# A graph layer's gathering loop: passes of four groups in place of eight, and the mixer's finish split over two rows of 49 passes

## The edit

The loop body holds one pass of four groups instead of two. The finish of the mixer is spread over two rows of 49 passes: scaling and squares in the first, then one pass with the root and the tanh of all norms, then 49 passes that load the mixer's tile and the input's tile, multiply, add and store the sum. The tail's tile loop no longer has the joining operation, and loads one tile in place of two. GpSimd issues one nop per group ahead of its four indirect DMAs instead of one ahead of each.

```diff
-def ring_steps(eng, finish, *stages):
+def ring_steps(eng, finish, middle, join, *stages):
...
-    def two(j, end):
-        for q in range(2):
-            step(2 * j + q, (j - 1, TP * q) if end else None)
-
-    step(0)
-    step(1)
-    two(1, True)
-    with eng.Fori(2, NT + 1) as j:
-        two(j, True)
-    finish(NT, 0)
-    with eng.Fori(NT + 1, NS // TP // 2) as j:
-        two(j, False)
-    if NS // TP % 2:
-        step(NS // TP - 1)
+    step(0, nothing, 0)
+    step(1, nothing, 0)
+    step(2, finish, 0)
+    with eng.Fori(1, NT) as u:
+        step(u + 2, finish, u)
+    step(NT + 2, middle, 0)
+    step(NT + 3, join, 0)
+    with eng.Fori(1, NT) as u:
+        step(u + (NT + 3), join, u)
+    with eng.Fori(2 * NT + 3, NS // TP) as it:
+        step(it, nothing, 0)
...
@@ sync, gathering loop
+            def join(u, g):
+                if g == 2 and (not isinstance(u, int) or u):
+                    sp.wait_ge(ft, u + NT)
+                    sp.dma_start(e.mix_d[bass.ds((u - 1) * P, P), :], mix_t).then_inc(ft_st, 16)
+                if g == 3 and (not isinstance(u, int) or u < NT):
+                    sp.wait_ge(ft_st, 16 * u + 16 * NT)
+                    sp.wait_ge(ft_sq, NT)
+                    sp.dma_start(mix_t, e.mix_d[bass.ds(u * P, P), :]).then_inc(ft_ld, 16)
+                    sp.dma_start(x_t, io["x"][bass.ds(u * P, P), :]).then_inc(ft_ld, 16)
...
@@ gpsimd, gathering loop
+                pool.nop(nofuse=True)
                 for t in range(TP):
-                    pool.nop(nofuse=True)
                     pool.indirect_dma_start(y[k][:, t], None, e.y_d, bass.IndirectOffsetOnAxis(
                         ap=pay[k][:, t, DST:DST + 1].bitcast(U32), axis=0)).then_inc(y_in[k][t], 16)
...
@@ vector, gathering loop
+            def join(u, g):
+                if g == 2:
+                    dve.wait_ge(gam_v, 7)
+                    dve.wait_ge(ft_ld, 32 * u + (16 * NT + 32))
+                    dve.scalar_tensor_tensor(out=mix_t, in0=mix_t, scalar=col(dl, u), in1=x_t, op0=ALU.mult,
                                              op1=ALU.add).then_inc(ft, 1)
...
@@ scalar, gathering loop
+            def middle(_, g):
+                if g == 0:
+                    act.wait_ge(ft_sq, NT)
+                    act.activation(nf2, nf2, ACT.Sqrt).then_inc(gam_a, 1)
+                if g == 2:
+                    act.wait_ge(gam_v, 4)
+                    act.activation(th, nf2, ACT.Tanh).then_inc(gam_a, 1)
...
@@ tail
-                sp.dma_start(raw(e, i), io["x"][i * P:(i + 1) * P, :]).then_inc(x_ld[i % NX], 16)
-                sp.dma_start(mixed[:, i % NX], e.mix_d[i * P:(i + 1) * P, :]).then_inc(x_ld[i % NX], 16)
+                sp.dma_start(raw(e, i), e.mix_d[i * P:(i + 1) * P, :]).then_inc(x_ld[i % NX], 16)
...
-            def joined(i):
-                dve.wait_ge(x_ld[i % NX], X0 + 32 * (i // NX + 1))
-                dve.scalar_tensor_tensor(out=raw(e, i), in0=mixed[:, i % NX], scalar=col(dl, i), in1=raw(e, i),
-                                         op0=ALU.mult, op1=ALU.add).then_inc(xm, 1)
...
-            tile_steps_unrolled((node, 2), (added, 5), (joined, 4), (inverse, 4), (moments, 7), (stats, 6), (spread, 8), (normed, 9))
+            tile_steps_unrolled((node, 2), (added, 5), (inverse, 4), (moments, 7), (stats, 6), (spread, 8), (normed, 9))
```

More of the change, by code:

```diff
@@ L107, in tile_steps_unrolled, with step @@
                 f(n - lag)
-def ring_steps(eng, finish, *stages):
-    def step(it, end=None):
+def ring_steps(eng, finish, middle, join, *stages):
+    def step(it, hook, u):
         for k in range(TP):
@@ L118, in step @@
                     f(it - 1, k - lag + TP)
-            if end:
-                finish(end[0], end[1] + k)
-    def two(j, end):
-        for q in range(2):
-            step(2 * j + q, (j - 1, TP * q) if end else None)
-    step(0)
-    step(1)
-    two(1, True)
-    with eng.Fori(2, NT + 1) as j:
-        two(j, True)
-    finish(NT, 0)
-    with eng.Fori(NT + 1, NS // TP // 2) as j:
-        two(j, False)
-    if NS // TP % 2:
-        step(NS // TP - 1)
+            hook(u, k)
+    step(0, nothing, 0)
[9 more added lines that the diff above has]
+        step(it, nothing, 0)
     for k in range(max(lag for _, lag in stages)):
@@ L139, in ring_steps, with nothing @@
                 f(NS // TP - 1, k - lag + TP)
+def nothing(*_):
+    pass
 def steps(eng, n, step):
@@ L1209, in phase_gather @@
     io = e.io
-    mix_t, bres = ar.take(D), ar.take(D)
+    mix_t, x_t, bres = ar.take(D), ar.take(D), ar.take(D)
     junk = ar.take(D // 2).bitcast(BF16)
-    nf2, o2, gam = (e.stat[:, k] for k in (3, 9, 10))
+    nf2, o2, gam, dl, th = (e.stat[:, k] for k in (3, 9, 10, 6, 7))
     ft_ld, ft, ft_sq, ft_st, gam_v, gam_a = (S(n) for n in (
-        "mix_ld", "mix_scaled", "mix_square", "mix_restored", "gam_vec", "gam_act"))
-    def nothing(*_):
-        pass
+        "mix_ld", "mix_changed", "mix_square", "mix_restored", "gam_vec", "gam_act"))
     def blocks(k):
@@ L1242, in finish @@
             def finish(u, g):
-                if g == 0 and (not isinstance(u, int) or u):
+                if g == 2 and (not isinstance(u, int) or u):
                     sp.wait_ge(ft, u)
                     sp.dma_start(e.mix_d[bass.ds((u - 1) * P, P), :], mix_t).then_inc(ft_st, 16)
-                if g == 1:
+                if g == 3 and (not isinstance(u, int) or u < NT):
                     free(sp, ft_st, 16 * u)
@@ L1249, in finish @@
                     sp.dma_start(mix_t, e.mix_d[bass.ds(u * P, P), :]).then_inc(ft_ld, 16)
-            ring_steps(sp, finish, (load, 0))
-            sp.wait_ge(ft_st, 16 * NT)
+            def middle(_, g):
+                finish(NT, g)
+            def join(u, g):
+                if g == 2 and (not isinstance(u, int) or u):
+                    sp.wait_ge(ft, u + NT)
+                    sp.dma_start(e.mix_d[bass.ds((u - 1) * P, P), :], mix_t).then_inc(ft_st, 16)
+                if g == 3 and (not isinstance(u, int) or u < NT):
+                    sp.wait_ge(ft_st, 16 * u + 16 * NT)
+                    sp.wait_ge(ft_sq, NT)
+                    sp.dma_start(mix_t, e.mix_d[bass.ds(u * P, P), :]).then_inc(ft_ld, 16)
+                    sp.dma_start(x_t, io["x"][bass.ds(u * P, P), :]).then_inc(ft_ld, 16)
+            ring_steps(sp, finish, middle, join, (load, 0))
+            join(NT, 2)
+            sp.wait_ge(ft_st, 2 * NT * 16)
         @block.gpsimd
@@ L1262, in gather @@
                 free(pool, dot_rdy, s + 1 - TP)
+                pool.nop(nofuse=True)
                 for t in range(TP):
-                    pool.nop(nofuse=True)
                     pool.indirect_dma_start(y[k][:, t], None, e.y_d, bass.IndirectOffsetOnAxis(
                         ap=pay[k][:, t, DST:DST + 1].bitcast(U32), axis=0)).then_inc(y_in[k][t], 16)
-            ring_steps(pool, nothing, (gather, 0))
+            ring_steps(pool, nothing, nothing, nothing, (gather, 0))
         @block.vector
@@ L1346, in finish, with middle @@
             def finish(u, g):
-                if isinstance(u, int) and u == NT:
-                    return
-                if g == 0:
+                if g == 2:
                     dve.wait_ge(ft_ld, 16 * u + 16)
                     dve.scalar_tensor_tensor(out=mix_t, in0=mix_t, scalar=col(gam, u), in1=bres, op0=ALU.mult,
+                                             op1=ALU.add).then_inc(ft, 1)
+            def middle(_, g):
+                if g == 1:
+                    dve.wait_ge(gam_a, 2)
+                    link(dve.tensor_scalar(nf2, nf2, MIN_NORM, None, ALU.max))
+                    link(dve.reciprocal(dl, nf2))
+                if g == 3:
+                    dve.wait_ge(gam_a, 3)
+                    link(dve.tensor_scalar(th, th, MAXN, None, ALU.min))
+                    link(dve.tensor_tensor(dl, dl, th, ALU.mult))
+            def join(u, g):
[3 more added lines that the diff above has]
+                    dve.scalar_tensor_tensor(out=mix_t, in0=mix_t, scalar=col(dl, u), in1=x_t, op0=ALU.mult,
                                              op1=ALU.add).then_inc(ft, 1)
@@ L1358, in _ @@
             link(dve.tensor_scalar(gam, gam, ATANH_MAXN, 1.0, ALU.mult, ALU.min))
-            ring_steps(dve, finish, (dot1, 1), (sources, 0), (dot2, 1), (factor, 0), (dot3, 1), (vectors(0), 0),
+            ring_steps(dve, finish, middle, join, (dot1, 1), (sources, 0), (dot2, 1), (factor, 0), (dot3, 1), (vectors(0), 0),
                        (raised(0), 0), (top, 0), (vectors(1), 0), (raised(1), 0))
@@ L1400, in finish, with middle @@
                     act.activation(junk, mix_t, ACT.Square, accum_out=col(nf2, u)).then_inc(ft_sq, 1)
+            def middle(_, g):
+                if g == 0:
+                    act.wait_ge(ft_sq, NT)
+                    act.activation(nf2, nf2, ACT.Sqrt).then_inc(gam_a, 1)
+                if g == 2:
+                    act.wait_ge(gam_v, 4)
```

(26 more changed lines are left out.)

## What the kernel has to compute

```python
es, ev = ys[dst], yv[dst]                 # the gather, one row of 256 for each edge
m0a = wA * es * sh0
m0b = wD * jnp.einsum('eud,ed->eu', ev, sh1) * INV_SQRT3
m1a = wB[:, :, None] * es[:, :, None] * sh1[:, None, :]
m1b = wC[:, :, None] * ev * sh0[:, :, None]
ns = jax.ops.segment_sum(jnp.concatenate([m0a, m0b], 1), src, num_segments=N)
nv = jax.ops.segment_sum(jnp.concatenate([m1a, m1b], 1), src, num_segments=N)
...
ft = conv1d(ft, w_res, pad=0) + b_res[None, :, None]      # mixer's last step
n = clip(norm(ft)); fx = tanh(n) * ft / n                 # expmap0, then capped at 1 - 1e-5
...
x = x + gnn(xn, ...) + mixer(xn)
x = x + ffn(layernorm(x))
```

## Baseline

| | before |
|---|---|
| time, median of 3 runs (lowest, highest) | 4965.39 us (4959.66, 4965.74) |
| profiled execution: time, span | 4972.04 us, 4970.2 us |
| mean granted TensorE clock | 0.964 |
| busy: PE, DVE, ACT, POOL | 4241.5, 3783.1, 3243.4, 3341.9 us |
| last group of the gathering loop starts its mask sum | about 4450 us after the start |

### Its profile

How to read it: one execution, slowest core, us unless ns; L and a number is a source line. 1 busy time by engine, 2 the same in 40 slices (tenths; PEclk the granted TensorE clock), 3 DMA queues, 4 the chain that set the end, 5 groups by cost and what they waited for, 6 DMA issues and landing times. The chain is left out here.

```text
span 4970.2 us, 105953 instructions
## 1 busy us (share of the span) xinstructions
PE 4241.5 (85%) x16332; PEld 2309.7 (46%) x16333; DVE 3783.1 (76%) x9505; ACT 3243.4 (65%) x10357; POOL 3341.9 (67%) x3494
## 2 busy tenths in 40 slices
PE   4888899878888888768888888888888888889898
PEld 3676555566666666522222222222222322236566
DVE  7666666778888888768888888888888888869223
ACT  5454343378888888457777777777777777767222
POOL 4777777777777777767777777777777777752500
PEclk9999999999999999979999999999999999999999
DMA  4444444444444444356667776767777777754000
GB/s 135 133 158 155 150 149 153 141 139 137 137 136 136 135 136 137 115 177 204 202 202 205 205 205 203 206 201 207 203 207 205 205 207 206 204 165 139 30 17 27
DMA packets 511293, 796.31 MB, mean 160 GB/s; under 512 B 167272, under 2 KB 283880, under 8 KB 510957
## 3 DMA queue, kind: packets, MB, share of 16 engines
q0 software_dynamic: 159744, 441.38, 26.4%
q1 hardware_dynamic: 351212, 351.88, 26.1%
HBM read 524.47 MB, written 268.45 MB: 160 GB/s over the span
## 5 line engine op out<-in xcount | busy, mean ns | idle before, releaser
L1265 POOL DMA_INDIRECT region_c<-y_d,scratch x1712 | 1668.9, 975 | 639.2 <-issue 426.2
L1430 PE MATMUL ring<-region_c,scratch 128*128 128x512 f32 x3424 | 1769.6, 641 | 311.0 <-DVE region_c L1343 307.8
L536 POOL DMA_INDIRECT sorted_d<-scratch x1616 | 1570.0, 972 | 550.7 <-issue 498.2
L1430 PEld LDWEIGHTS ring<-region_c,scratch 128*128 128x128 f32 x3424 | 599.4, 195 | 959.9 <-issue 959.9
L1042 PE MATMUL ring<-scratch 128*128 128x256 f32 x3232 | 880.6, 398 | 191.2 <-DVE scratch L627 104.9
L1373 ACT ACTIVATE bank<-region_c,scratch 128x64 f32<-128x64 f32 x3424 | 959.7, 303 | 31.5 <-DMA region_c<-y_d,scratch 30.9
L1382 ACT ACTIVATE acc<-ring x857 | 505.1, 589 | 570.0 <-PE ring L1430 312.7
L1042 PEld LDWEIGHTS ring<-scratch 128*128 128x128 f32 x3232 | 576.4, 192 | 445.5 <-DVE scratch L627 157.3
L1373 ACT ACTIVATE scratch<-region_c,scratch 128x64 f32<-128x64 f32 x1712 | 575.1, 336 | 0.0
L1306 DVE TENSOR_TENSOR region_c<-region_c,scratch 128x384 f32<-128x384 f32 x856 | 468.8, 548 | 0.0
L1320 DVE TENSOR_TENSOR region_c<-bank,scratch 128x384 f32<-128x384 f32 x856 | 468.7, 548 | 0.0
(11 more groups left out here) (307 smaller groups left out, 6427.6 us busy)
## 6 DMA issues: line engine op xcount, KB each, us to landing
scratch<-sorted_d SPq DMA_DIRECT2D x856, 262.0 KB
region_c<-y_d,scratch POOLq DMA_INDIRECT x1712
sorted_d<-scratch POOLq DMA_INDIRECT x1616
region_c<-conv_d SPq DMA_DIRECT2D x49, 384.0 KB
conv_d<-acc SPq DMA_DIRECT2D x72, 256.0 KB
scratch<-mix_d SPq DMA_DIRECT2D x98, 128.0 KB
scratch<-in_a_dram SPq DMA_DIRECT2D x101, 64.0 KB
y_d<-acc SPq DMA_DIRECT2D x49, 128.0 KB
```

The costliest lines, as they stand in the source:

```text
L536: pool.indirect_dma_start(e.sorted_d, bass.IndirectOffsetOnAxis(ap=idx[:, slot:slot + 1], axis=0), rows[:, slot], None).then_inc(put[slot] ...
L1265: pool.indirect_dma_start(y[k][:, t], None, e.y_d, bass.IndirectOffsetOnAxis(ap=pay[k][:, t, DST:DST + 1].bitcast(U32), axis=0)).then_inc( ...
L1430: mm = pe.matmul(e.ring[:, bass.ds(now, 512)], hot[k][:, t], msg[k][:, t], start=False, stop=(t % 2 == 1), skip_group_check=True)
```

## Timing with the edit

New time over old: 0.9861, so faster.

| | before | after |
|---|---|---|
| time, median | 4965.57 us (4 runs) | 4894.45 us (4 runs: 4893.23 to 4899.77) |
| ratio to before, 95% interval | | 0.9861 (0.9844 to 0.9878) |
| profiled execution: span | 4970.2 us | 4891.9 us |
| first to last gather issued by GpSimd | 2142.4 to 4437.6: 2295.2 us | 2137.9 to 4377.1: 2239.2 us |
| from the last gather to the end | 532.6 us | 514.8 us |

The change took 71 us, 1.4%. Between the two profiled executions the difference is 78.3 us: 56.0 in the gathering loop, 17.8 behind it, and 4.5 ahead of it. The last lies in a phase that the diff does not touch: the first gather was issued between 2132.9 and 2142.4 us in the eight profiled executions of this study.

The account below looks back on a forecast made before the run. The prediction took GpSimd to bound the gathering loop most of the time. From 4965 us it took 75 (loop) and 10 (nops), added 5 (root and tanh), took 5 (tail): 4880 us, between 4785 and 4985 us.

Parts of the forecast that it names:

- The prediction's 75 us for the loop, out of the 5.3 us stops: Gathering loop: without ScalarE's 5.3 us stall per body, half of 0.47 us a group over 428 groups returns; 75 us taken.
- A body that is too long to be held ready; half the length should be held.: ScalarE's loop end: the 5.3 us stall is the cost of jumping back over a long body; half the length removes or shrinks it.
- Three nops less per group, 10 us: GpSimd in the gathering loop: removing three nops per group may shorten the 0.30 us gaps a little, 10 us gained.
- The joining operation is free in the gathering loop, and worth 5 us in the tail: Join of 0.48 us uses VectorE's slack in every fourth group; 49 joins leave the tail, 24 us, of which 5 us counted.
- Root and tanh, 5 us: Root and tanh of the mixer's finish: they cost some 5 us once, added to the time.

## Afterwards

### Why the prediction was right, and where it was not

**The main cause: ScalarE no longer stops at the end of its loop body to fetch its own code.** In the kernel before, ScalarE stood still for about 5.2 us at each of 47 jumps back (245.4 us in all), packets of instructions were fetched during each of these stops, and the program fetched some 240 such packets that the changed kernel does not fetch. VectorE waited for ScalarE (47.5 us in a stretch of 860, 2.5 after the change), and GpSimd, which sets the pace of the gathering loop, for VectorE. With bodies of one pass put into the kernel before, where the mixer's finish then also takes one pass in place of two, the gathering loop took 67.9 us less and the kernel 4900.5 us against 4961.5, 61 us less where the whole change gave 71. With ScalarE's body alone put back to two passes in the changed kernel, 23 of the stops came back and the time was 4948.9 us.

**The prediction's 75 us for the loop, out of the 5.3 us stops.** The mechanism held: 68 us in the profiled executions and 61 in the measured times by the shorter body alone. That the size came out near was in part luck. The prediction took GpSimd's own pace as 4.90 us a group, from its busy time and the idle time labelled "issue", and halved the 0.47 us that were left over. But the 0.30 us between two gathers are there also where the trace puts the idle time down to VectorE, as before this gather of the kernel before:

```profile
3138.40 0.94 POOL L1265 DMA_INDIRECT region_c<-y_d,scratch  x1 [0.30 <-DVE region_c L1306]
```

Four gathers of 0.975 us with four gaps of 0.305 us make 5.12 us a group, so about 0.26 us of 5.38 were waiting, some 110 us over 428 groups, and 68 of them came back.

The stops do not cost their length. That the four sets of buffers take up a part of it is the likely reason, which no run tested. The loss for each stop is given here in two ways: from the gathering time of one profiled execution of each kernel over that of the same kernel without the stops, and from the ratio of the measured times to the kernel before, where the changed kernel has 0.9861. In the first line the kernel without the stops is the kernel before with bodies of one pass, at 0.9873; the other three are the changed kernel with ScalarE's bodies alone at two passes, one of them with 56 instructions put ahead of all its loops, one with 8 more instructions in the body of the second row of passes. The second way is free of the drift of some 11 us between the three sets of runs of the kernel before.

| kernel | stops | mean length | loss for each, gathers | loss for each, ratios |
|---|---|---|---|---|
| before | 47 | 5.2 us | 67.9 / 47 = 1.4 us | 1.3 us |
| two passes on ScalarE, 56 instructions later | 23 | 4.4 us | 16.7 / 23 = 0.7 us | 1.2 us |
| two passes on ScalarE, longer second row | 23 | 5.6 us | 46.7 / 23 = 2.0 us | 2.4 us |
| two passes on ScalarE | 23 | 5.8 us | 59.8 / 23 = 2.6 us | 2.5 us |

Length alone does not explain this: by the ratios a stop of 5.2 us cost 1.3 us and one of 5.6 us 2.4 us. The kernels differ in more than length, and what sets the loss stays open.

**"A body that is too long to be held ready; half the length should be held."** The outcome was right, the reason given was not the whole: a long body stops or does not stop by its place in the program. Bodies of 295 and 303 executed instructions stood in one kernel, and only the one of 303 stopped. Moving both 56 places on, by 56 instructions ahead of the loops, made that one run without stops and the other stop at every jump; making the free one 8 longer than it was, 303 as well, left it free. ScalarE's body of one pass (149 and 153 instructions) had no stop in any place that it had here. The Trainium skill, Runtime: NRT & Kernel Launch, section Instruction fetch mechanics, says that a taken branch to a page outside the two that are held forces a fetch of that page before execution goes on. The trace agrees in kind: in every stop of the four kernels that have them, one to three packets of instructions are fetched, and the place decides. How large the unit is that is held was not measured.

**Three nops less per group, 10 us.** This term was nothing. The gap between two gathers of GpSimd is 0.30 us with a nop between them and 0.30 us without. First come two gathers of the kernel before, then two of the same group in the changed kernel:

```profile
3117.64 0.95 POOL L1265 DMA_INDIRECT region_c<-y_d,scratch  x1 [0.30 <-issue]
3118.90 0.94 POOL L1265 DMA_INDIRECT region_c<-y_d,scratch  x1 [0.30 <-issue]
```

```profile
3118.27 0.94 POOL L1275 DMA_INDIRECT region_c<-y_d,scratch  x1 [0.30 <-issue]
3119.52 0.95 POOL L1275 DMA_INDIRECT region_c<-y_d,scratch  x1 [0.30 <-issue]
```

**The joining operation is free in the gathering loop, and worth 5 us in the tail.** Both halves missed, and by luck they nearly cancelled. In the tail the distance between tiles fell from 2.30 to 2.01 us, and the part behind the gathering loop became 17.8 us shorter; with the join put back it was 15.4 us longer. The step that failed was to call the tail bound by TensorE because it had no idle time ahead of its main group. It has none in the changed kernel either, where the same tiles come 0.29 us faster (groups by line, 4420 to 4532 us):

```profile
L1716 PE MATMUL ring<-scratch 128*128 128x128 f32 x312 | 41.4, 276 | 0.0
```

Another group of TensorE did wait in the kernel before, 7.3 us in the stretch from which the prediction read (4480 to 4592 us), and for 3.4 of them the trace names VectorE:

```profile
L1710 PE MATMUL bank<-ident,acc 128*128 128x128 f32 x90 | 20.7, 313 | 7.3 <-DVE acc L1580 3.4
```

VectorE set the pace: it was busy for 105.00 us of a stretch of 105.00 in the tail of the kernel before, TensorE for 98.20. The operation of 0.48 us for each tile left VectorE, and 0.29 us of it came back; VectorE is now busy for 86.05 us of 91.00 and TensorE for 89.01, and which of them sets the new pace was not tested. The Trainium skill, Perfetto Trace Analysis, says in its opening note that the busy time of matmuls is a bad measure of how near a kernel is to its peak, since they are pipelined. The trace agrees in that the matmuls of the main group take 276 ns in the mean and show no idle time at either pace. In the gathering loop the join cost 8.5 us in one profiled execution of each: 2230.7 us without it, 2239.2 with it. So moving the join gave 7 us in the profiled executions, and in the measured times nothing that can be told: 4896.7 us with the join in the tail, 4894.5 with it in the loop.

**Root and tanh, 5 us.** The size was fair as far as it shows: the gathering loop took 2227.3 us with bodies of one pass alone, and 2230.7 us with the root and tanh added, the finish split and three nops less, 3.4 us more for all of these together.

**The sum.** Forecast 4965 - 75 - 10 + 5 - 5 = 4880 us; measured 4894.45. By profiled executions the change took 78.3 us: 67.9 by the shorter body, less 11.9 given back by the second row of passes with its root, tanh and joins, then 17.8 behind the loop, and 4.5 ahead of it, where the kernels do not differ. The terms that missed are the nops that gave nothing, the join that was not free in the loop, and the loop itself, some 7 us smaller than forecast; the tail gave part of it back.

### What to carry to other kernels

Look for idle time "issue" of several microseconds that returns once per loop body on an engine off the critical path, and for packets of the instruction queue inside it: in this kernel the two together meant that code was fetched again at each jump. A body of half the length cured it at every place tried here, while a long body ran free in one place and stopped in the next after an unrelated edit, so compare kernels with that in mind. Where work is moved off an engine, price both ends by a run each. And don't take TensorE for the bound because one of its groups shows no idle time; compare the busy time of every engine over the stretch, which here was 105.00 of 105.00 us for VectorE.

### What was not expected of the hardware

- 56 instructions ahead of two loops, put where ScalarE idles, moved its 23 stops from the first loop to the second: the gathers took 2255.9 us in place of 2299.0.
- The same kind of stop is 4.4 to 5.8 us in the mean on ScalarE and 0.6 to 1.4 us on VectorE, whose body of 374 executed instructions also fetched its code at each jump (117 packets more than the changed kernel). What makes the difference stays open.
- 23 stops of 5.8 us cost nearly as much as 47 of 5.2 us, 55 against 61 us of measured time. The kernels differ in more than the length of the stops, and the reason stays open.
